# Filler products ahead of the first matmul: 35 of 128 columns for 9 of 512, cleared by GpSimd instead of VectorE

## The edit

The tile is cleared by GpSimd, as its first instruction and over its first 128 columns only, in place of a clearing of 512 columns by VectorE. The filler matmuls take 128 columns instead of 512, with the same stationary operand, and there are 35 instead of 9. Everything else is the same.

```diff
-        WARM = 9
+        WARM = 35
...
         @block.gpsimd
         def _(pool):
 
+            nc.gpsimd.memset(kt_hi[:, 0, 0, 0].bitcast(F32), 0.0).then_inc(warm_ready, 1)
             nc.gpsimd.memset(ident[:], 0.0).then_inc(zeroed, 1)
...
         @block.vector
         def _(dve):
-            nc.vector.memset(in_kt(kt_hi, 0).bitcast(F32), 0.0).then_inc(warm_ready, 1)
-
...
             pe.wait_ge(warm_ready, 1)
             for n in range(WARM):
-                pe.matmul(kv_bank[1][:], kt_hi[:, 0, 0, 0], in_kt(kt_hi, 0), start=True, stop=True)
+                pe.matmul(kv_bank[1][:, 0:P], kt_hi[:, 0, 0, 0], kt_hi[:, 0, 0, 0], start=True, stop=True)
             pe.wait_ge(ident_ready, 1)
```

## What the kernel has to compute

```python
z_l, z_g, v = h @ W_lang.T, h @ W_grav.T, h @ W_V.T
zn  = z_l / max(norm(z_l), EPS)
A_l = max(zn @ zn.T, 0) * not_eye                # per graph, 256 x 256
A_g = exp(-d2(z_g) / (2 * sigma**2)) * not_eye
K   = w * rows_to_one(A_l * adj) + (1 - w) * rows_to_one(A_g * adj)
out = (K @ v) @ W_O.T
y   = layernorm(h + out)                         # x: (32, 256, 512) float32
```

## The kernel as it stood

| what | value |
|---|---|
| time, median of 3 runs | 648.58 us (647.92 to 648.69) |
| the profiled execution: time, span | 648.58 us, 646.8 us |
| TensorE busy | 638.5 us, 99% of the span |
| chain that ended last | TensorE 98% |
| VectorE / ScalarE / GpSimd busy | 534.9 / 384.1 / 136.5 us |
| first two casts of `w_lang` on ScalarE | start at 3.96 us, 1.14 us for both |
| wait of `m_hi` transposes for ScalarE, at 23.45 us | 0.55 us |

### Its profile

One profiled execution on the slowest core, in us unless ns is written; L12 is line 12 of the kernel. 1 busy time (PEld: TensorE's weight loads), 2 busy tenths in 40 slices (PEclk: granted clock), 3 DMA queues, 4 the chain that ended last, 5 costly groups with the idle time before them and its releaser, 6 DMA issues.

```text
span 646.8 us, 10734 instructions
## 1 busy us (share of the span) xinstructions
PE 638.5 (99%) x2861; PEld 529.2 (82%) x2861; DVE 534.9 (83%) x1431; ACT 384.1 (59%) x709; POOL 136.5 (21%) x287
## 2 busy tenths in 40 slices
PE   9999999999999999999999999999999999999996
PEld 7888888888888888888888888888888888888884
DVE  6874979798897978889797988879788887978786
ACT  5544545656565565656556575655657565565775
POOL 3612011211221121122112112221211222121132
PEclk9999999999999999999999999999999999999999
DMA  9321757483765748385574938657492865546353
GB/s 299 80 62 61 187 142 165 133 244 96 216 161 171 199 128 249 94 245 143 160 198 138 250 83 242 148 163 193 141 250 79 253 141 161 160 151 192 100 184 123
DMA packets 141509, 106.48 MB, mean 165 GB/s; under 512 B 40112, under 2 KB 115632, under 8 KB 141488
## 3 DMA queue, kind: packets, MB, share of 16 engines
q1 hardware_dynamic: 140768, 104.40, 57.9%
q0 software_dynamic: 288, 1.05, 0.5%
q10 hardware_dynamic: 432, 0.79, 0.3%
HBM read 65.80 MB, written 40.40 MB: 164 GB/s over the span
## 4 chain that ended last, share of the span: by engine, by line
PE 98%; ACT 0%; DVE 0%; issue 0%; POOL 0%; POOLq 0%
PE bank L1425 62%; PE bank L1515 18%; PE bank L1520 15%; PE bank L1472 2%; PE bank L1493 1%; PE bank L1561 0%; PE bank L1482 0%; PE bank L1477 0%; ACT y L821 0%; PE bank L1448 0%; PE bank L1451 0%; PE bank L1452 0%; POOL last_rstd L680 0%; DVE xq L1322 0%; DVE m_lo L1316 0%
## 5 line engine op out<-in xcount | busy, mean ns | idle before, releaser
L761 ACT ACTIVATE p_hi<-bank,m_scale 128x512 fp32r<-128x512 f32 x128 | 86.2, 684 | 54.9 <-PE bank L1520 53.8
L1061 DVE SCALAR_TENSOR_TENSOR p_lo<-bank,m_scale,p_hi 128x512 fp32r<-128x512 f32 x128 | 94.2, 747 | 19.0 <-ACT p_hi L761 18.9
L1520 PE MATMUL bank<-hT_lo,m_hi 128*128 128x512 f32 x384 | 107.8, 389 | 0.0
L1425 PE MATMUL bank<-wvo_hi,hT_hi 128*128 128x512 f32 x256 | 99.8, 390 | 0.0
L1425 PE MATMUL bank<-wvo_hi,hT_lo 128*128 128x512 f32 x256 | 99.6, 389 | 0.0
L1425 PE MATMUL bank<-wvo_lo,hT_hi 128*128 128x512 f32 x256 | 99.6, 389 | 0.0
L1425 PE MATMUL bank<-p_hi,hT_hi 128*128 128x512 f32 x256 | 99.6, 389 | 0.0
L1425 PE MATMUL bank<-p_lo,hT_hi 128*128 128x512 f32 x256 | 99.6, 389 | 0.0
L1520 PEld LDWEIGHTS bank<-hT_lo,m_hi 128*128 128x128 f32 x384 | 72.1, 188 | 15.0
L628 POOL TENSOR_TENSOR rnorm<-norm,minus_half 128x2 f32<-128x2 f32 x32 | 34.8, 1088 | 231.0 <-DVE norm L1089 231.0
L1515 PE MATMUL bank<-hT_hi,m_lo 128*128 128x512 f32 x192 | 69.5, 389 | 0.0
(11 more groups left out here) (164 smaller groups left out, 1266.7 us busy)
## 6 DMA issues: line engine op xcount, KB each, us to landing
x_blk<-in_x SPq DMA_DIRECT2D x128, 128.0 KB, 3.4
x_spill<-xs SPq DMA_DIRECT2D x30, 512.0 KB, 3.8
xq<-x_spill SPq DMA_DIRECT2D x120, 128.0 KB, 3.4
x_nat<-in_x SPq DMA_DIRECT2D x30, 512.0 KB, 4.0
out_y<-y SPq DMA_DIRECT2D x30, 512.0 KB, 3.4
k_spill<-work SPq DMA_DIRECT2D x30, 256.0 KB, 2.2
work<-k_spill SPq DMA_DIRECT2D x120, 64.0 KB, 2.2
r_row<-r_spill SPq DMA_DIRECT2D x32, 128.0 KB, 3.5
```

The costliest lines, as they stand in the source:

```text
L761: nc.scalar.activation(p_hi[:, :, j, g, :], src[:].rearrange("p (b n) -> p b n", b=2), ACT.Copy, scale=m_scale[:, g, j:j + 1]).then_inc(pr ...
L1061: nc.vector.scalar_tensor_tensor(out=p_lo[:, :, j, g, :], in0=src[:].rearrange("p (b n) -> p b n", b=2), scalar=m_scale[:, g, j:j + 1], in ...
L1425: last = pe.matmul(dst, lhsT, rhs, start=(n == 0), stop=(n == len(steps) - 1))
L1520: last = pe.matmul(pbank(k)[:], md_hi[:, g, 0] if i == 0 else m_hi[:, g, i, c], lo[i], start=False, stop=(i == DT - 1))
```

## Timing with the edit

Change in run time: +0.7%.

The changed kernel takes 652.98 us (median of four runs, 652.17 to 653.59) against 648.63 us (647.92 to 648.79) before. The ratio is 1.007, with a 95% interval of 1.0058 to 1.0084: it is 4.35 us slower, 0.7%, and the interval lies wholly above 1.

A forecast was written before the change was run, and what follows sets the result against it. The prediction took TensorE to bound the kernel: real products start 6.1 us late, the clock gives back 0.6 us, and the remaining 5.4 us goes straight to the end, making 654.0 us, range 647.8 to 655.0.

The forecast's parts named there:

- a late first product moves the end one for one: TensorE's opening: whatever moves the first real product moves the kernel's end by the same amount, unless an operand is late.
- a narrow product gets no cheaper in step with its columns: Filler: a 128-column product of four-byte data costs more than its share of columns, judged from the 128x128 transposes.
- it costs as much as a 512-wide one: Filler, taken as likeliest: about 12 products at 0.445 us, then 23 at 0.23 us, ending near 11.7 us.
- The price I named as second: Filler: narrow products priced like the 128x128 transposes, 0.109 us at the higher clock; about 1.2 us late, 649.8 us.
- the clock would be up by 6.6 us whatever the filler: Opening: late real products no longer run at the lower clock, which gives back 0.6 us.
- the forecast delay of 5.4 us: Kernel end: real products start 6.1 us late, 0.6 us comes back, and the rest goes straight to the end.

## Looking back

### Why the prediction was right in direction and near in size, and where its terms were wrong

The change replaced nine 512-column filler products by 35 of 128 columns ahead of TensorE's first real product, and let GpSimd clear the tile. I predicted 654.0 us, 5.4 us slower; the kernel took 652.98 against 648.63 us, 4.35 us slower, within the range of 647.8 to 655.0 us.

**The main cause.** It has two parts. A narrow product costs far more than its share of columns: 0.215 us at the lower clock, where one of four times the columns costs 0.427 us. And the narrow products did not bring the clock up, so every one of them was paid at the lower level. The filler held the in-order queue of TensorE until 8.61 instead of 5.55 us, with the operand of the first real product cast at about 4.6 us: 3.06 us. The first block then ran at the lower level until about 12.1 us and took 4.43 instead of 3.26 us: 1.17 us. The sum, 4.23 us, reappears in the last product of the kernel, 644.55 against 640.33 us.

**That a late first product moves the end one for one: right.** TensorE is 98% of the chain that ended last in both kernels, and the end of the first block and the last product of the kernel moved alike against the kernel before: by 4.23 and 4.22 us in the changed kernel, 1.22 and 1.18 us with 18 products of 128 columns, 0.51 and 0.51 us with no filler, 2.26 and 2.28 us with 20 products of 512 columns, -0.66 and -0.64 us with nine of 512 columns cleared by GpSimd. An operand that came late broke the rule in one execution, with 18 products of 256 columns: its block ended 0.74 us sooner, but TensorE waited 1.46 us for VectorE at 19.50 us, and the last product came 0.94 us later.

**That a narrow product gets no cheaper in step with its columns: right. That it costs as much as a 512-wide one: wrong, by a factor of two.** This was the mis-sized term. I had put the end of the filler near 11.7 us; it came at 8.6 us. The price I named as second, that of the 128x128 transposes (0.109 us at the higher clock, twice that at the lower), was the right one. A kernel that ran each shape eight times showed what sets it: at the lower clock 128 stationary columns cost 0.207 us with 64 moving columns and 0.214 us with 256, and 64 stationary columns cost 0.107 us with 128 moving. Each narrow product has a weight load of its own, and that load, hidden behind a 512-wide product, is the likely price that was paid 35 times. The Trainium skill says in "TensorE: Matmul & The Clock Gate", section "Back-to-back issue gap", that the spacing in a stream of load and product pairs is set by both operations; the runs agree. The Trainium skill's section "LDWEIGHTS (loading the stationary operand)" of "TensorE: Matmul & The Clock Gate" makes the load time follow the number of stationary columns, which agrees too (0.214 and 0.107 us for 128 and 64), but its figure would be 0.107 us for 128 columns, an estimate from that page; the measured 0.21 us at 1.2 GHz decides, while the 0.105 to 0.112 us at 2.4 GHz lie near it.

**That the clock would be up by 6.6 us whatever the filler, so that the late products get 0.6 us back: wrong, and of the wrong sign.** The clock rose at about 12.1 us, and the block took 1.17 us more instead of 0.6 us less. I had taken from the kernel before that the clock comes up at a fixed time, and had no row with narrow products to show it. With 20 wide products instead, whose filler ended at 8.35 us, the block took 2.72 us and the kernel 650.98 us. The moments of all eight traces, each read from the distances between starts in one execution:

| ahead of the first block | first product | first of 256 or 512 columns | clock up at about |
|---|---|---|---|
| 9 of 512 columns (before) | 1.54 us | 1.54 us | 6.6 us |
| 9 of 512, cleared by GpSimd | 1.40 us | 1.40 us | 5.3 us |
| 20 of 512 | 1.54 us | 1.54 us | 6.2 us |
| 18 of 256 | 1.18 us | 1.18 us | 4.7 us |
| none | 4.99 us | 4.99 us | 8.2 us |
| 18 of 128 | 1.07 us | 4.97 us | 9.8 us |
| 32 of 64 and 128, then 16 wide | 1.54 us | 6.68 us | 10.7 us |
| 35 of 128 (changed) | 1.08 us | 8.61 us | 12.1 us |

Counted from the first product of 256 or 512 columns the rise came 3.2 to 5.1 us later in all eight. Counted from the first product of any width it came 3.2 to 5.1 us later in the five kernels without narrow ones, and 8.7, 9.2 and 11.0 us later in the three with them. Why narrow products did not bring it up is not shown. The Trainium skill says in "TensorE: Matmul & The Clock Gate", section "What's actually happening", that the clock is gated by default and activity releases it; the traces agree in that the opening of each kernel runs at the lower level first. The 35 narrow products in a row, 7.5 us without a pause, were not followed by a rise until 3.5 us of wide ones had run.

**How the two errors add.** The filler's end was put 3.1 us too late, and the clock was credited with 0.6 us where it cost 1.2 us. Together the forecast delay of 5.4 us was 1.2 us over the 4.2 us in the trace. That the total came close is luck: the errors have opposite signs. With the right price and the same belief about the clock the prediction had 649.8 us, 3.2 us too little. An estimate from the traces says how much the clock did: had it been up from 6.6 us, the 35 products would have ended near 7.6 us (26 at 0.215 us, 9 at 0.105 us), and with the 2.72 us that the block took behind 20 wide products it would have ended near 10.3 us, 1.5 us later than before. The other 2.7 of the 4.2 us are the clock's.

**The clearing by GpSimd: harmless, as taken.** With nine wide filler products and GpSimd clearing, the kernel took 648.11 us beside 648.57 us of the kernel before (ratio 0.9996, 0.9982 to 1.0010).

### What to carry to other kernels

Filler that is to bring the clock up has to be wide, as these traces show it, and has to end by the time the first operand is ready: 18 products of 128 columns gained nothing over no filler at all (649.87 against 649.30 us), while 18 of 256 columns cost the same time each and had the clock up before they ended. Measure whether filler is worth having at all: here even the wide one gained nothing that stands clear of the noise. Price a short product by the larger of its stream and what its stationary columns cost, not by its moving columns alone. And replacing few wide instructions by many narrow ones with an equal sum of columns is not neutral where each loads its stationary operand anew.

### What the runs showed of the hardware that was not expected

- An fp32r product with 128 stationary columns costs 0.21 us at 1.2 GHz and 0.11 us at 2.4 GHz for 64 up to 256 moving columns; with 64 stationary columns it is 0.107 and 0.06 us for 64 and 128 moving ones.
- TensorE stood as 100% busy in 4 to 8 us of the changed kernel, and the clock stayed at the lower level for another 4 us. A busy share of 100% in the profile does not tell that the clock will rise.
- The column of the granted clock reads 1.00 for 0 to 4, 4 to 8 and 8 to 12 us of the changed kernel, although products of 512 columns start 0.427 us apart there. In the opening the level has to be read from the distance of starts:

```profile
4.00:8.00 4.00, 4.00 (x21) 4.00 (x20) 2.59 (x4) 2.28 (x4) 1.66 (x2) 1.00 1.01 347
8.00:12.00 4.00, 4.00 (x12) 3.32 (x12) 1.29 (x2) 1.14 (x2) 0.00 (x0) 1.00 1.04 368
```

(stretch, length, then busy time and instructions of TensorE, its weight loads, VectorE, ScalarE and GpSimd, granted clock, DMA share, GB/s; the changed kernel)

- Nine wide filler products of the kernel before are hardly worth anything themselves: with no filler, and GpSimd clearing the tile, the kernel took 649.30 us beside 648.97 us, ratio 0.9994 with an interval of 0.9976 to 1.0013.
